# The expert tiles of a sorted mixture of experts: where the owner words are read, and which step takes the down product

## The chip, the cores and the metric

One core of one Trainium2 chip runs the whole program. The metric is the time of one execution in device microseconds; the number for a kernel is the median of its runs. Lower is better.

## What is computed

One transformer layer on x of 8 x 512 rows of 256 values, all in 32-bit floats: layer norm, latent attention with 16 heads, and beside it a mixture of 32 experts of which each row takes 6, plus a shared expert. Only the routed experts matter here:

```python
scores = jax.nn.sigmoid(x @ gate_w)
topk_w, topk_i = jax.lax.top_k(scores, TOP_K)
topk_w = topk_w / (jnp.sum(topk_w, axis=-1, keepdims=True) + 1e-20)
...
g = jnp.einsum('td,edf->tef', x, wg)
u = jnp.einsum('td,edf->tef', x, wu)
act = jax.nn.silu(g) * u
routed = jnp.einsum('tef,efd,te->td', act, wd, combine)
```

Here H is 256 values per row, an expert is 96 wide (FE), and there are NE = 32 experts.

## The kernel before

The program has stages one after the other: the latents and the first four batches' heads, in which GpSimd also scatters every row into the places of its six experts (`sorted_x`, rows sorted by expert); then the sorted experts; then the last four batches' heads, in which GpSimd gathers the experts' results (`sorted_y`) and adds them up. The change touches the middle stage alone, `sorted_tiles` (L1919).

The sorted rows are NTILE = 224 tiles of 128 rows, each of one expert. Which expert owns tile c stands in one byte on the chip; four such bytes are a word, and `words` (L1938) is that row of words. An engine that needs the owner of a tile loads the word into a register of its sequencer (`value_load`, L2006 on TensorE and L2094 on VectorE; with bounds, so register work and an assertion come behind each load), shifts and masks it, and makes an address of it. The owner picks the expert's weights for the up product (L2032), for the down product (L2050), and the column of the row's share that the activations are multiplied by (L2105).

The tiles run as a software pipeline. In step j each engine does one part for several tiles, in the order in which its own program lists them; the engines meet at semaphores, and a wait holds up everything behind it on that engine's sequencer. Up to 32 steps are one iteration i of a Python loop (ITER, NIT = 7), so everything is unrolled, but `read`, the words already loaded, starts empty in every iteration.

- TensorE, in step j: the two transposes of tile j (`xt_ps`, L2021; every second step a wait for the rows, `in_loaded`); the up product of tile j-1 (four instructions, L2032) behind a wait for its copied transpose (`xt_copied`); in every fourth step the load of the owner word for tiles j to j+3 (L2038); the turn, that is the transpose, of the activations of tile j-2 (L2042) behind a wait for `act_done`; the down product of tile j-3 (two instructions, L2050) behind waits for the turned activations (`at_copied`) and for the space in PSUM (`y_copied`, L2049). In the first steps of an iteration the words of the tiles before it are loaded again, ahead of the up product (L2026).
- ScalarE, in step j: copy of the transposes of tile j (L2065), silu of tile j-1 (L2070), copy of the down product of tile j-3 to `rows_out` (L2078).
- VectorE, in step j: gate times up times share for tile j-1 (L2107, `act_f`, `act_done`), then the copy of the turned activations of tile j-2 (L2112, `at`, `at_copied`).
- SyncE issues all transfers in one queue, for each pair r of tiles: in the first iteration the weights of the experts, chunk by chunk, in the second the loads for the last heads; then the store of pair r-2 (L1974) behind a wait for `y_copied`, and behind it the load of pair r+3 (L1970) behind a wait for `act_done`. `rows_in` has four buffers of a pair (AHEAD).

```python
sp.wait_ge(y_copied, 2 * r + 2)              # store(r), L1973
...
if r >= 2:
    store(r - 2)                             # L1986
if AHEAD <= r + AHEAD - 1 < NTILE // 2:
    load(r + AHEAD - 1, (d + AHEAD - 1) % AHEAD)
```

Of the kernel before, what the change touches and what calls it, by code (L numbers as in the profile page):

```python
# [10 lines left out]
ALU = mybir.AluOpType  # L11
# [3 lines left out]
P = 128  # L15
# [1903 lines left out]
def sorted_tiles(nc, ctx, sem, last, rope_dram, nqt_dram, kt_dram, nkv_dram, wq_dram, wvo_dram, done,  # L1919
# [13 lines left out]
    xt = [sb(f"xt_e{i}", [P, KC, P]) for i in range(2)]  # L1933
    hidden = [sb(f"hidden{i}", [P, FE]) for i in range(2)]
    act_f = [sb(f"act_f{i}", [P, FE]) for i in range(2)]
    at = [sb(f"at{i}", [FE, P]) for i in range(2)]
    ALL_LAST = sum((NE - 1) << 8 * k for k in range(4))
    words = expert_row[:].bitcast(I32)  # L1938

    xt_ps = [ps[:, i, 0:H] for i in range(2)]  # L1940
# [14 lines left out]
        for i in range(NIT):  # L1955
            body(i)

    def tile(i, j, lag):

        c = ITER * i + j - lag  # L1960
        return None if isinstance(c, int) and not 0 <= c < NTILE else c

    with nc.Block() as block:
        @block.sync
# [31 lines left out]
        @block.tensor  # L1996
        def _(pe):
            pe.wait_ge(expert_loaded, 16)

            def steps(i, js):  # L2000

                read = {}

                def read_experts(j):
                    first = ITER // 4 * i + j // 4
                    read[j // 4] = pe.value_load(words[0:1, bass.ds(first, 1)], min_val=0, max_val=ALL_LAST)  # L2006

                def expert_of(j):
                    if j // 4 not in read:
                        read_experts(j)  # L2010
                    return (read[j // 4] >> 8 * (j % 4)) & (NE - 1)

                for j in js:
                    par = j % 2
                    c = tile(i, j, 0)
                    if c is not None:
                        if par == 0:
                            pe.wait_ge(in_loaded[j // 2 % AHEAD], 16 * (PAIRS // AHEAD * i + j // (2 * AHEAD)) + 16)

                        for kc in range(KC):  # L2020
                            mm = pe.transpose(xt_ps[par][:, kc * P:(kc + 1) * P],  # L2021
                                              rows_in[j // 2 % AHEAD][:, par, kc * P:(kc + 1) * P], ident[:])
                        mm.then_inc(xt_ready, 1)
                    c = tile(i, j, 1)
                    if c is not None:
                        owner = expert_of(j - 1)  # L2026
                        pe.wait_ge(xt_copied, c + 1)
                        if c % EACH == 0 and c // EACH < weights.CHUNKS:

                            pe.wait_ge(chunk_loaded[c // EACH], 16 * (KC + 1))  # L2030
                        for kc in range(KC):
                            mm = pe.matmul(gu_ps[1 - par], xt[1 - par][:, kc, :],  # L2032
                                           wgu_sb[kc][:, bass.ds(owner, 1), :].rearrange("p a f -> p (a f)"),
                                           start=kc == 0, stop=kc == KC - 1)
                        mm.then_inc(gu_ready, 1)
                    if j % 4 == 0 and tile(i, j, 0) is not None:

                        read_experts(j)  # L2038
                    c = tile(i, j, 2)
                    if c is not None:  # L2040
                        pe.wait_ge(act_done, c + 1)
                        pe.transpose(at_ps[par], act_f[par][:], ident[:]).then_inc(at_ready, 1)  # L2042
                    c = tile(i, j, 3)
                    if c is not None:
                        owner = expert_of(j - 3)
                        pe.wait_ge(at_copied, c + 1)
                        if not (isinstance(c, int) and c < 2):

                            pe.wait_ge(y_copied, c - 1)  # L2049
                        pe.matmul(y_ps[1 - par], at[1 - par][:],  # L2050
                                  wd_sb[:, bass.ds(owner, 1), :].rearrange("p a h -> p (a h)"), start=True, stop=True)\
                          .then_inc(y_ready, 1)

            iterations(pe, lambda i: steps(i, range(ITER)))
            steps(NIT, range(3))

        @block.scalar
        def _(act):
            def steps(i, js):
                for j in js:  # L2060
                    par = j % 2
                    c = tile(i, j, 0)
                    if c is not None:
                        act.wait_ge(xt_ready, c + 1)
                        act.activation(xt[par][:].rearrange("p k t -> p (k t)"), xt_ps[par], ACT.Copy)\  # L2065
                           .then_inc(xt_copied, 1)
                    c = tile(i, j, 1)
                    if c is not None:
                        act.wait_ge(gu_ready, c + 1)
                        act.activation(hidden[1 - par][:], gu_ps[1 - par][:, 0:FE], ACT.Silu).then_inc(silu_done, 1)  # L2070
                    c = tile(i, j, 3)
                    if c is not None:
                        r = c // 2
                        act.wait_ge(y_ready, c + 1)
                        if c % 2 == 0 and r >= OUT:

                            act.wait_ge(out_stored[r % OUT], 16 * (r // OUT))
                        act.activation(rows_out[r % OUT][:, c % 2, :], y_ps[1 - par], ACT.Copy)\  # L2078
                           .then_inc(y_copied, 1)

            iterations(act, lambda i: steps(i, range(ITER)))
            steps(NIT, range(3))

        @block.vector
        def _(dve):
            dve.wait_ge(expert_loaded, 16)

            def steps(i, js):
# [12 lines left out]
                for j in js:  # L2101
                    par = j % 2
                    c = tile(i, j, 1)
                    if c is not None:
# [5 lines left out]
                    if c is not None:  # L2110
# [4 lines left out]
            steps(NIT, range(3))  # L2115


# [57 lines left out]
```

## Time and profile before

| what | us |
|---|---|
| median of 3 runs (1369.25 to 1371.03) | 1369.69 |
| the profiled execution, as timed | 1366.74 |
| its span, first to last instruction | 1365.0 |
| TensorE busy, whole span | 1272.1 (93%) |
| VectorE / ScalarE / GpSimd busy | 849.5 / 823.8 / 591.4 |
| the stage of the sorted experts, first transpose to the end of its last copy | 600.8 to 946 |
| mean granted TensorE clock, whole span | 0.977 |

PE is TensorE's matmul side and PEld its weight loads, which run beside the matmuls; DVE is VectorE, ACT ScalarE, POOL GpSimd, SP SyncE; a q behind a name is the engine's sequencer. Matmuls are pipelined and their ends are modelled, so that the starts of the matmuls, not their lengths, tell how fast TensorE goes on. Lengths in a timeline are from the first start to the last end of the instructions merged in a row. A number like L2032 is a line of the kernel.

### The profile page before, as it was taken

The numbers are of one execution on the slowest core, as the hardware profiler recorded it, in microseconds if no ns is written. First come the engines' busy times: TensorE is split into PE (matmuls) and PEld (weight loads), VectorE is DVE, ScalarE is ACT, GpSimd is POOL, SyncE is SP. The second block draws the span as 40 slices with busy tenths as digits, with TensorE's granted clock in tenths as the row PEclk, the third lists the DMA queues.
The fourth block names the chain that finished last, engine by engine and source line by source line (L and its number), as shares of the span: only waits on it lengthen the run. The fifth ranks groups of instructions, "written<-read, shape, count | busy, mean of one in ns | idle before, by whom it ended". The sixth has DMA issues, their size and how long they took to land. (4 is left out here: it accounts for less than half of the span.)

```text
span 1365.0 us, 24449 instructions
## 1 busy us (share of the span) xinstructions
PE 1272.1 (93%) x7193; PEld 937.3 (69%) x7193; DVE 849.5 (62%) x3207; ACT 823.8 (60%) x2294; POOL 591.4 (43%) x510
## 2 busy tenths in 40 slices
PE   4999859999999999979999999997999999999996
PEld 3566536667766766667788888886666766666764
DVE  4587678877787788713333333333787777777773
ACT  1455427776666677625556666664676677677672
POOL 1111107776765766610000000000888888888840
PEclk9899979999999999979999999999999999999998
DMA  9977664343366333349976666664666776766631
GB/s 351 389 286 279 239 242 136 130 133 131 129 233 229 128 125 125 105 156 326 341 228 187 188 186 187 190 182 137 104 127 107 139 129 114 137 125 131 121 66 47
DMA packets 158548, 240.32 MB, mean 176 GB/s; under 512 B 16406, under 2 KB 131286, under 8 KB 153558
## 3 DMA queue, kind: packets, MB, share of 16 engines
q1 hardware_dynamic: 110614, 174.77, 38.1%
q0 software_dynamic: 36864, 53.50, 18.8%
q10 hardware_dynamic: 10944, 10.49, 2.7%
q8 instruction: 64, 1.05, 0.3%
q14 instruction: 62, 0.51, 0.1%
HBM read 122.05 MB, written 116.65 MB: 175 GB/s over the span
## 5 line engine op out<-in xcount | busy, mean ns | idle before, releaser
L1562 POOL DMA_INDIRECT l_sums<-sorted_y,slot_no x192 | 303.2, 1579 | 421.2 <-DMA l_sums<-base_dram 363.0
L1095 POOL DMA_INDIRECT sorted_x<-f_xn_row,slot_no x192 | 201.3, 1049 | 49.2 <-issue 44.7
L1240 ACT ACTIVATE f_prob<-f_prob,f_negmax 128x512 f32<-128x512 f32 (+3 forms) x256 | 142.3, 556 | 124.9 <-DVE f_negmax L1314 123.5
L2107 DVE SCALAR_TENSOR_TENSOR act_f<-hidden,rows_in,ps 128x96 f32<-128x96 f32 x224 | 70.4, 314 | 229.9 <-ACT hidden L2070 229.9
L1713 ACT ACTIVATE l_prob<-l_prob,l_negmax 128x512 f32<-128x512 f32 (+3 forms) x256 | 141.9, 555 | 116.9 <-DVE l_negmax L1789 115.7
L2032 PE MATMUL ps<-wgu_sb,xt_e 128*128 x896 | 185.9, 330 | 0.5 <-issue 0.3
L1143 PE MATMUL ps<-kt_s,f_qt 128*128 128x512 f32 (+3 forms) x512 | 171.3, 447 | 8.1 <-DVE f_qt L1305 7.0
L1602 PE MATMUL ps<-l_kt,l_qt 128*128 128x512 f32 (+3 forms) x512 | 170.3, 447 | 5.1 <-DVE l_qt L1780 4.5
L1789 DVE CUSTOM_DVE_ANT_0 l_prob<-ps,mask_add 128x512 f32<-128x512 f32 (+3 forms) x256 | 121.0, 486 | 71.3 <-issue 70.0
L1314 DVE CUSTOM_DVE_ANT_0 f_prob<-ps,mask_add 128x512 f32<-128x512 f32 (+3 forms) x256 | 121.0, 486 | 70.7 <-issue 69.8
L2032 PEld LDWEIGHTS ps<-wgu_sb,xt_e 128*128 128x128 f32 x896 | 141.6, 192 | 2.9 <-issue 2.3
L2050 PE MATMUL ps<-wd_sb,at 96*128 x448 | 139.3, 392 | 1.0 <-issue 0.5
L2078 ACT ACTIVATE rows_out<-ps 128x256 f32<-128x256 f32 x224 | 86.0, 384 | 80.7 <-PE ps L2050 80.7
L1143 PEld LDWEIGHTS ps<-kt_s,f_qt 128*128 128x128 f32 x512 | 82.4, 191 | 47.2 <-DVE f_negmax L1314 13.7
L1602 PEld LDWEIGHTS ps<-l_kt,l_qt 128*128 128x128 f32 x512 | 82.5, 191 | 42.8 <-DVE l_negmax L1789 13.7
L2065 ACT ACTIVATE xt_e<-ps 128x256 f32<-128x256 f32 x224 | 84.6, 378 | 18.5 <-PE ps L2021 18.5
L2021 PE MATMUL ps<-ident,rows_in 128*128 128x128 f32 x448 | 87.1, 275 | 6.4 <-DMA rows_in<-sorted_x 3.6
L2070 ACT ACTIVATE hidden<-ps 128x96 f32<-128x96 f32 x224 | 56.3, 251 | 52.6 <-PE ps L2032 52.5
L2021 PEld LDWEIGHTS ps<-ident,rows_in 128*128 128x128 f32 x448 | 62.8, 142 | 31.2 <-DMA rows_in<-sorted_x 5.9
L1622 PE MATMUL ps<-ident,l_prob 128*128 128x128 f32 x640 | 80.4, 273 | 1.6 <-ACT l_prob L1713 1.6
L1163 PE MATMUL ps<-ident,f_prob 128*128 128x128 f32 x640 | 80.4, 273 | 1.4 <-ACT f_prob L1240 1.4
L1622 PEld LDWEIGHTS ps<-ident,l_prob 128*128 128x128 f32 x640 | 73.8, 141 | 8.1 <-ACT l_pt L1720 1.7
(192 smaller groups left out, 2554.4 us busy)
## 6 DMA issues: line engine op xcount, KB each, us to landing
sorted_x<-zeros SPq DMA_DIRECT2D x14, 2304.0 KB, 9.8
rows_in<-sorted_x SPq DMA_DIRECT2D x112, 288.0 KB, 3.1
sorted_y<-rows_out SPq DMA_DIRECT2D x112, 256.0 KB, 2.1
f_norms<-norm_dram SPq DMA_DIRECT2D x64, 128.0 KB, 3.0
l_norms<-norm_dram SPq DMA_DIRECT2D x64, 128.0 KB, 3.3
wgu_sb<-in_wgu SPq DMA_DIRECT2D x16, 384.0 KB, 5.4
x_in<-in_x SPq DMA_DIRECT2D x8, 512.0 KB, 10.3
xn_dram<-xn SPq DMA_DIRECT2D x8, 512.0 KB, 3.9
```

Of the source, the lines that this page charges most:

```text
L1095: pool.indirect_dma_start(sorted_x, bass.IndirectOffsetOnAxis(ap=slot_no[:, t, k:k + 1], axis=0), xn_row[buf][:], None).then_inc(scattered ...
L1143: mm = pe.matmul(s_ps[k % 2][:, 0:w], qt[g // 2 % 2][g % 2][:, n * P:w], kt_s[:, b, 0:w], start=True, stop=True)
L1240: act.activation(prob[:, i, qt, 0:w], prob[:, i, qt, 0:w], ACT.Exp, bias=negmax[:, i, qt:qt + 1], scale=-1.0, accum_out=rowsum[:, g // 2 % ...
L1314: dve.tensor_tensor_reduce(prob[:, i, qt, 0:w], s_ps[k % 2][:, 0:w], mask[:, S - w:S], -1.0, -MASKED, ALU.add, ALU.min, negmax[:, i, qt:qt ...
L1562: pool.indirect_dma_start(sums[n % NSUM][:, t, :], None, sorted_y, bass.IndirectOffsetOnAxis(ap=slot_no[:, TT * GROUPS[n] + t, k:k + 1], a ...
L1602: mm = pe.matmul(s_ps[k % 2][:, 0:w], qt[g // 2 % 2][g % 2][:, n * P:w], kt[b - HB][:, 0:w], start=True, stop=True)
L1622: mm = pe.transpose(pt_ps[:, at:at + P], prob[:, g % 2, qt_no, kt_no * P:(kt_no + 1) * P], ident[:])
L1713: act.activation(prob[:, i, qt, 0:w], prob[:, i, qt, 0:w], ACT.Exp, bias=negmax[:, i, qt:qt + 1], scale=-1.0, accum_out=rowsum[:, g // 2 % ...
L1789: dve.tensor_tensor_reduce(prob[:, i, qt, 0:w], s_ps[k % 2][:, 0:w], mask[:, S - w:S], -1.0, -MASKED, ALU.add, ALU.min, negmax[:, i, qt:qt ...
L2021: mm = pe.transpose(xt_ps[par][:, kc * P:(kc + 1) * P], rows_in[j // 2 % AHEAD][:, par, kc * P:(kc + 1) * P], ident[:])
L2032: mm = pe.matmul(gu_ps[1 - par], xt[1 - par][:, kc, :], wgu_sb[kc][:, bass.ds(owner, 1), :].rearrange("p a f -> p (a f)"), start=kc == 0, ...
L2050: pe.matmul(y_ps[1 - par], at[1 - par][:], wd_sb[:, bass.ds(owner, 1), :].rearrange("p a h -> p (a h)"), start=True, stop=True)\
```

## The change

The steps are no longer divided into iterations: one Python loop runs over all steps on each of the three engines, and the list of loaded words and the owners of the tiles live through the whole loop. A word is loaded in every fourth step as the last thing in the step, on TensorE and on VectorE, and without bounds. The down product takes tile j-4 (LAG) where it took tile j-3; the copy to `rows_out` on ScalarE moves with it. On TensorE the order in a step becomes: transposes of tile j, up product of tile j-1, down product of tile j-4, turn of the activations of tile j-2, load of the word. On VectorE the copy of the turned activations comes first in a step and the product second. `at` has three buffers where it had two, and TensorE's wait for `y_copied` is left only in the steps after the last up product. SyncE's program stays as it is.

```diff
@@ -1933,8 +1933,7 @@
     xt = [sb(f"xt_e{i}", [P, KC, P]) for i in range(2)]
     hidden = [sb(f"hidden{i}", [P, FE]) for i in range(2)]
     act_f = [sb(f"act_f{i}", [P, FE]) for i in range(2)]
-    at = [sb(f"at{i}", [FE, P]) for i in range(2)]
-    ALL_LAST = sum((NE - 1) << 8 * k for k in range(4))
+    at = [sb(f"at{i}", [FE, P]) for i in range(3)]
     words = expert_row[:].bitcast(I32)
 
     xt_ps = [ps[:, i, 0:H] for i in range(2)]
@@ -1955,10 +1954,17 @@
         for i in range(NIT):
             body(i)
 
-    def tile(i, j, lag):
-
-        c = ITER * i + j - lag
-        return None if isinstance(c, int) and not 0 <= c < NTILE else c
+    LAG = 4
+
+    def tile(c):
+
+        return c if 0 <= c < NTILE else None
+
+    def owner_of(eng, words_read, c):
+
+        if c % 4 == 0:
+            words_read.append(eng.value_load(words[0:1, bass.ds(c // 4, 1)]))
+        return (words_read[-1] >> 8 * (c % 4)) & (NE - 1)
 
     with nc.Block() as block:
         @block.sync
@@ -1996,123 +2002,81 @@
         @block.tensor
         def _(pe):
             pe.wait_ge(expert_loaded, 16)
-
-            def steps(i, js):
-
-                read = {}
-
-                def read_experts(j):
-                    first = ITER // 4 * i + j // 4
-                    read[j // 4] = pe.value_load(words[0:1, bass.ds(first, 1)], min_val=0, max_val=ALL_LAST)
-
-                def expert_of(j):
-                    if j // 4 not in read:
-                        read_experts(j)
-                    return (read[j // 4] >> 8 * (j % 4)) & (NE - 1)
-
-                for j in js:
-                    par = j % 2
-                    c = tile(i, j, 0)
-                    if c is not None:
-                        if par == 0:
-                            pe.wait_ge(in_loaded[j // 2 % AHEAD], 16 * (PAIRS // AHEAD * i + j // (2 * AHEAD)) + 16)
-
-                        for kc in range(KC):
-                            mm = pe.transpose(xt_ps[par][:, kc * P:(kc + 1) * P],
-                                              rows_in[j // 2 % AHEAD][:, par, kc * P:(kc + 1) * P], ident[:])
-                        mm.then_inc(xt_ready, 1)
-                    c = tile(i, j, 1)
-                    if c is not None:
-                        owner = expert_of(j - 1)
-                        pe.wait_ge(xt_copied, c + 1)
-                        if c % EACH == 0 and c // EACH < weights.CHUNKS:
-
-                            pe.wait_ge(chunk_loaded[c // EACH], 16 * (KC + 1))
-                        for kc in range(KC):
-                            mm = pe.matmul(gu_ps[1 - par], xt[1 - par][:, kc, :],
-                                           wgu_sb[kc][:, bass.ds(owner, 1), :].rearrange("p a f -> p (a f)"),
-                                           start=kc == 0, stop=kc == KC - 1)
-                        mm.then_inc(gu_ready, 1)
-                    if j % 4 == 0 and tile(i, j, 0) is not None:
-
-                        read_experts(j)
-                    c = tile(i, j, 2)
-                    if c is not None:
-                        pe.wait_ge(act_done, c + 1)
-                        pe.transpose(at_ps[par], act_f[par][:], ident[:]).then_inc(at_ready, 1)
-                    c = tile(i, j, 3)
-                    if c is not None:
-                        owner = expert_of(j - 3)
-                        pe.wait_ge(at_copied, c + 1)
-                        if not (isinstance(c, int) and c < 2):
-
-                            pe.wait_ge(y_copied, c - 1)
-                        pe.matmul(y_ps[1 - par], at[1 - par][:],
-                                  wd_sb[:, bass.ds(owner, 1), :].rearrange("p a h -> p (a h)"), start=True, stop=True)\
-                          .then_inc(y_ready, 1)
-
-            iterations(pe, lambda i: steps(i, range(ITER)))
-            steps(NIT, range(3))
+            read, owner = [], {}
+            for j in range(NTILE + LAG):
+                c = tile(j)
+                if c is not None:
+                    if c % 2 == 0:
+                        pe.wait_ge(in_loaded[c // 2 % AHEAD], 16 * (c // (2 * AHEAD)) + 16)
+
+                    for kc in range(KC):
+                        mm = pe.transpose(xt_ps[c % 2][:, kc * P:(kc + 1) * P],
+                                          rows_in[c // 2 % AHEAD][:, c % 2, kc * P:(kc + 1) * P], ident[:])
+                    mm.then_inc(xt_ready, 1)
+                c = tile(j - 1)
+                if c is not None:
+                    if c % EACH == 0 and c // EACH < weights.CHUNKS:
+
+                        pe.wait_ge(chunk_loaded[c // EACH], 16 * (KC + 1))
+                    pe.wait_ge(xt_copied, c + 1)
+                    for kc in range(KC):
+                        mm = pe.matmul(gu_ps[c % 2], xt[c % 2][:, kc, :],
+                                       wgu_sb[kc][:, bass.ds(owner[c], 1), :].rearrange("p a f -> p (a f)"),
+                                       start=kc == 0, stop=kc == KC - 1)
+                    mm.then_inc(gu_ready, 1)
+                c = tile(j - LAG)
+                if c is not None:
+                    if tile(j - 1) is None:
+                        pe.wait_ge(y_copied, c - 1)
+                    pe.wait_ge(at_copied, c + 1)
+                    pe.matmul(y_ps[c % 2], at[c % 3][:],
+                              wd_sb[:, bass.ds(owner[c], 1), :].rearrange("p a h -> p (a h)"), start=True, stop=True)\
+                      .then_inc(y_ready, 1)
+                c = tile(j - 2)
+                if c is not None:
+                    pe.wait_ge(act_done, c + 1)
+                    pe.transpose(at_ps[c % 2], act_f[c % 2][:], ident[:]).then_inc(at_ready, 1)
+                if tile(j) is not None:
+                    owner[j] = owner_of(pe, read, j)
 
         @block.scalar
         def _(act):
...
-                    c = tile(i, j, 3)
...
+            for j in range(NTILE + LAG):
...
+                c = tile(j - LAG)
...
         @block.vector
         def _(dve):
             dve.wait_ge(expert_loaded, 16)
-
-            def steps(i, js):
-
-                read = {}
-
-                def read_experts(j):
-                    first = ITER // 4 * i + j // 4
-                    read[j // 4] = dve.value_load(words[0:1, bass.ds(first, 1)], min_val=0, max_val=ALL_LAST)
-
-                def expert_of(j):
-                    if j // 4 not in read:
-                        read_experts(j)
-                    return (read[j // 4] >> 8 * (j % 4)) & (NE - 1)
-
-                for j in js:
-                    par = j % 2
-                    c = tile(i, j, 1)
-                    if c is not None:
-                        share = rows_in[(j - 1) // 2 % AHEAD][:, 1 - par, bass.ds(H + expert_of(j - 1), 1)]
-                        dve.wait_ge(silu_done, c + 1)
-                        dve.scalar_tensor_tensor(act_f[1 - par][:], hidden[1 - par][:], share,
-                                                 gu_ps[1 - par][:, FE:2 * FE], ALU.mult, ALU.mult).then_inc(act_done, 1)
-                    c = tile(i, j, 2)
-                    if c is not None:
-                        dve.wait_ge(at_ready, c + 1)
-                        dve.tensor_copy(at[par][:], at_ps[par]).then_inc(at_copied, 1)
-
-            iterations(dve, lambda i: steps(i, range(ITER)))
-            steps(NIT, range(3))
+            read, owner = [], {}
+            for j in range(NTILE + 2):
+                c = tile(j - 2)
+                if c is not None:
+                    dve.wait_ge(at_ready, c + 1)
+                    dve.tensor_copy(at[c % 3][:], at_ps[c % 2]).then_inc(at_copied, 1)
+                c = tile(j - 1)
+                if c is not None:
+                    share = rows_in[c // 2 % AHEAD][:, c % 2, bass.ds(H + owner[c], 1)]
+                    dve.wait_ge(silu_done, c + 1)
+                    dve.scalar_tensor_tensor(act_f[c % 2][:], hidden[c % 2][:], share,
+                                             gu_ps[c % 2][:, FE:2 * FE], ALU.mult, ALU.mult).then_inc(act_done, 1)
+                if tile(j) is not None:
+                    owner[j] = owner_of(dve, read, j)
 
 
 # ---- launch: one core; inputs and outputs as the reference has them ----
```

## Rows read from the trace of the kernel before

**Rows 1.** Stretches: length, busy us (count) of PE, PEld, DVE, ACT, POOL, clock, DMA share, GB/s.
```profile
600.80:652.00 51.20, 48.68 (x276) 41.60 (x277) 15.12 (x59) 29.25 (x92) 0.00 (x0) 0.93 0.91 297
...
702.30:946.00 243.70, 241.68 (x1453) 207.09 (x1451) 83.12 (x325) 147.18 (x485) 0.00 (x0) 1.00 0.61 184
```

**Rows 2.** Chain that ended last, behind the stage: start us, us, what.
```profile
948.75 3.74 DMA l_sums<-base_dram
```

**Rows 3.** Timeline of TensorE, three steps: start us, us, engine, line, operation, out<-in, count.
```profile
759.78 0.38 PE L2021 MATMUL ps<-ident,rows_in 128*128 128x128 f32 x2
...
760.76 0.60 PE L2050 MATMUL ps<-wd_sb,at 96*128 x2
761.20 0.38 PE L2021 MATMUL ps<-ident,rows_in 128*128 128x128 f32 x2
761.41 0.82 PE L2032 MATMUL ps<-wgu_sb,xt_e 128*128 x4
762.07 0.27 PE L2042 MATMUL ps<-ident,act_f 128*96 128x128 f32 x1
...
762.61 0.38 PE L2021 MATMUL ps<-ident,rows_in 128*128 128x128 f32 x2
...
763.48 0.27 PE L2042 MATMUL ps<-ident,act_f 128*96 128x128 f32 x1
763.68 0.69 PE L2050 MATMUL ps<-wd_sb,at 96*128 x2
764.21 0.38 PE L2021 MATMUL ps<-ident,rows_in 128*128 128x128 f32 x2
```

**Rows 4.** L2006 from 703.5 to 749: count, ns min/median/max, first and last start us.
```profile
L2006 PEldq TENSOR_LOAD <-expert_row x7: 590/601/603, 708.7 to 744.3; - x7
L2006 PEldq FUSED_REGOPS  x7: 151/151/151, 709.3 to 744.9; - x7
```

**Rows 5.** L2006 from 749.5 to 751.5, where an iteration begins.
```profile
L2006 PEldq TENSOR_LOAD <-expert_row x2: 301/306/311, 749.7 to 750.8; - x2
```

**Rows 6.** Timeline of TensorE over the first step of that iteration.
```profile
750.23 0.38 PE L2021 MATMUL ps<-ident,rows_in 128*128 128x128 f32 x2
...
752.47 0.38 PE L2021 MATMUL ps<-ident,rows_in 128*128 128x128 f32 x2
```

**Rows 7.** Timeline of TensorE, first transposes of tiles 64 and 223.
```profile
702.33 0.38 PE L2021 MATMUL ps<-ident,rows_in 128*128 128x128 f32 x2
...
940.42 0.38 PE L2021 MATMUL ps<-ident,rows_in 128*128 128x128 f32 x2
```

**Rows 8.** Timeline of ScalarE, VectorE and SyncE beside group 3.
```profile
760.85 0.25 ACT L2070 ACTIVATE hidden<-ps 128x96 f32<-128x96 f32 x1 [0.21 <-PE ps L2032]
...
761.39 0.38 ACT L2078 ACTIVATE rows_out<-ps 128x256 f32<-128x256 f32 x1 [0.29 <-PE ps L2050]
761.39 0.32 DVE L2107 SCALAR_TENSOR_TENSOR act_f<-hidden,rows_in,ps 128x96 f32<-128x96 f32 x1 [0.98 <-ACT hidden L2070]
...
761.80 0.36 SPq L1974 DMA_DIRECT2D sorted_y<-rows_out  x1
...
762.21 1.24 SPq L1970 DMA_DIRECT2D rows_in<-sorted_x  x1
```

**Rows 9.** L2006 from 657 to 665.
```profile
L2006 PEldq TENSOR_LOAD <-expert_row x2: 299/302/305, 658.5 to 664.1; - x2
```

**Rows 10.** L2094 from 703.5 to 749, VectorE's loads of the words.
```profile
L2094 DVEq TENSOR_LOAD <-expert_row x8: 301/304/315, 704.3 to 746.0; - x8
```

**Rows 11.** L2049, the wait for PSUM space on TensorE's sequencer.
```profile
L2049 PEldq EVENT_SEMAPHORE  x222: 51/51/51, 610.5 to 944.6; - x111
```

**Rows 12.** Waits from 600.8 to 702.3: who for what, us, times, longest.
```profile
PE ps L2021 <- DMA rows_in<-sorted_x: 3.6, 5, 1.4
```

**Rows 13.** Loads of rows, issue to landing, from 600 to 702.
```profile
DMA to landing us min/median/max: 2.9/4.6/8.7
```

**Rows 14.** The same from 702 to 946.
```profile
DMA to landing us min/median/max: 2.8/3.0/4.7
```

More of the change, by code:

```diff
@@ L2057, in _ @@
         @block.scalar
         def _(act):
-            def steps(i, js):
-                for j in js:
-                    par = j % 2
-                    c = tile(i, j, 0)
-                    if c is not None:
-                        act.wait_ge(xt_ready, c + 1)
-                        act.activation(xt[par][:].rearrange("p k t -> p (k t)"), xt_ps[par], ACT.Copy)\
-                           .then_inc(xt_copied, 1)
-                    c = tile(i, j, 1)
-                    if c is not None:
-                        act.wait_ge(gu_ready, c + 1)
-                        act.activation(hidden[1 - par][:], gu_ps[1 - par][:, 0:FE], ACT.Silu).then_inc(silu_done, 1)
-                    c = tile(i, j, 3)
[L2072 to L2079, printed above, removed]
@@ L2081, in _ @@
-            iterations(act, lambda i: steps(i, range(ITER)))
-            steps(NIT, range(3))
+            for j in range(NTILE + LAG):
+                c = tile(j)
+                if c is not None:
+                    act.wait_ge(xt_ready, c + 1)
+                    act.activation(xt[c % 2][:].rearrange("p k t -> p (k t)"), xt_ps[c % 2], ACT.Copy)\
+                       .then_inc(xt_copied, 1)
+                c = tile(j - 1)
+                if c is not None:
+                    act.wait_ge(gu_ready, c + 1)
+                    act.activation(hidden[c % 2][:], gu_ps[c % 2][:, 0:FE], ACT.Silu).then_inc(silu_done, 1)
+                c = tile(j - LAG)
+                if c is not None:
+                    r = c // 2
+                    act.wait_ge(y_ready, c + 1)
+                    if c % 2 == 0 and r >= OUT:
+                        act.wait_ge(out_stored[r % OUT], 16 * (r // OUT))
+                    act.activation(rows_out[r % OUT][:, c % 2, :], y_ps[c % 2], ACT.Copy).then_inc(y_copied, 1)
@@ L2086, in _ @@
             dve.wait_ge(expert_loaded, 16)
-            def steps(i, js):
-                read = {}
-                def read_experts(j):
-                    first = ITER // 4 * i + j // 4
-                    read[j // 4] = dve.value_load(words[0:1, bass.ds(first, 1)], min_val=0, max_val=ALL_LAST)
-                def expert_of(j):
-                    if j // 4 not in read:
-                        read_experts(j)
-                    return (read[j // 4] >> 8 * (j % 4)) & (NE - 1)
[L2101 to L2104, printed above, removed]
-                        share = rows_in[(j - 1) // 2 % AHEAD][:, 1 - par, bass.ds(H + expert_of(j - 1), 1)]
-                        dve.wait_ge(silu_done, c + 1)
-                        dve.scalar_tensor_tensor(act_f[1 - par][:], hidden[1 - par][:], share,
-                                                 gu_ps[1 - par][:, FE:2 * FE], ALU.mult, ALU.mult).then_inc(act_done, 1)
-                    c = tile(i, j, 2)
-                    if c is not None:
-                        dve.wait_ge(at_ready, c + 1)
-                        dve.tensor_copy(at[par][:], at_ps[par]).then_inc(at_copied, 1)
-            iterations(dve, lambda i: steps(i, range(ITER)))
-            steps(NIT, range(3))
+            read, owner = [], {}
+            for j in range(NTILE + 2):
+                c = tile(j - 2)
+                if c is not None:
+                    dve.wait_ge(at_ready, c + 1)
+                    dve.tensor_copy(at[c % 3][:], at_ps[c % 2]).then_inc(at_copied, 1)
+                c = tile(j - 1)
+                if c is not None:
+                    share = rows_in[c // 2 % AHEAD][:, c % 2, bass.ds(H + owner[c], 1)]
[4 more added lines that the diff above has]
+                    owner[j] = owner_of(dve, read, j)
 def kernel(**inputs):
```

## The prediction

> **What bounds the kernel now.** I read the busy time by stretch first, since the change touches one stage. From tile 64 on TensorE is busy 241.68 of 243.70 us and at the full of its two clock levels (1.00), while VectorE and ScalarE have room and the DMA share is 0.61 [rows 1]. So the stage goes at TensorE's pace. It hands over in full: the chain that ended last goes on behind it with loads for the next stage [rows 2], so that a us saved or lost in the stage is one in the total.
>
> A busy TensorE can still be held up, because the ends of its matmuls are modelled. The starts show it. Two steps run from 759.78 to 762.61, 1.415 us each; the next, which holds a load of the owner word, runs from 762.61 to 764.21, 1.60 [rows 3]. In an ordinary step the slots are 0.21 for the transposes, 0.66 for the up product, 0.44 for the down product and 0.10, the rest, for the turn; in the long one the down product starts 0.20 behind the turn and takes 0.53 [rows 3]. Behind the load in TensorE's sequencer stand the turn and the down product with their waits and register work, and they come too late. Where an iteration of 32 steps begins, a word is loaded twice, once ahead of the up product that needs it: that step takes 750.23 to 752.47, 2.24 us [rows 6], 0.82 over.
>
> How much is that in all? From tile 64 to tile 223 are 159 steps in 940.42 - 702.33 = 238.09 us [rows 7]; at 1.415 they would take 225.0. The excess is **13.1 us**: five first steps at 0.82 (4.1), and 9.0 over 35 other loads, 0.26 each. I take it as the most that the change can win there; the step itself cannot get shorter, as the same nine matmuls stay.
>
> **The new step.** I lay it out with the durations of rows 3 and 8, from the start of the transposes of tile j. TensorE: transposes 0, up product 0.21, down product 0.87, turn 1.31, next step 1.415. Who is late?
>
> - Up product: the transposes end at 0.38 [rows 3]; ScalarE starts 0.03 behind a matmul's end (760.76 + 0.60, then 761.39) and a copy of this shape takes 0.38 [rows 3, 8], so the copy is there at 0.8, and wanted at 1.6.
> - Down product: tile j-4 was turned two steps back and its copy has landed long before. TensorE's wait for PSUM space costs its sequencer 0.05 [rows 11] at a place where the sequencer waits anyway; gone, it gives nothing beyond the excess above. The third `at` buffer issues nothing.
> - Turn: here the chain is new. The turn ends at 1.31 + 0.27 = 1.58. VectorE now copies it first and only then makes the product of tile j-1. The product starts 0.29 after its release even when VectorE is idle (silu ends at 760.85 + 0.25 = 761.10, product at 761.39 [rows 8]); I take the same behind the copy, whose own run lies beside that register work. So it starts at 1.58 + 0.03 + 0.29 = 1.90, ends at 2.22, and TensorE's sequencer sees it at about 2.26, which is **0.85** in the next step. The turn it releases is due at 1.31. Every step has that to spare, but the sequencer stands at this wait until 0.85 in each, and what is queued behind it is the word's load in every fourth step, then the next transposes and up product.
>
> So the load starts at 0.85, and the next transposes' weights are wanted when the turn starts, at 1.31. With a handover of 0.04 the cover is **0.42 us**. The register work of the bounds is gone (0.15 and an assertion [rows 4]). On VectorE the product and copy leave more than half of a step free, so its loads (0.30 [rows 10]) cost nothing.
>
> **What does the load take there?** This decides. In the middle of the old step TensorE's loads take 0.59 to 0.60 [rows 4], seven of seven in that block; where an iteration begins, with TensorE in the turn and the down product, 0.30 and 0.31 [rows 5]; and twice at the old place, too, 0.30 [rows 9]. The trace shows no cause. Bounds: 0.30, wholly hidden, to 0.60, late by 0.18, plus about 0.05 since the up product's register work is then no longer ahead either. I take 0.30, because the new place (down product running, few instructions queued) is nearest to rows 5.
>
> The Trainium skill, DMA: Bandwidth & Descriptors, section Latency and other measured facts, gives a floor of about 600 ns for a `tensor_load`. As a floor this trace contradicts it: 0.30 in rows 5, 9 and 10. As what TensorE usually pays, rows 4 agree, and by it the first rival below would be the forecast.
>
> **The transfers.** A step more for the down product moves SyncE's queue. ScalarE's copy for a pair's second tile ends now 1.99 into its step (761.39 + 0.38 against 759.78) and the load behind the store is issued at 2.43 [rows 3, 8]. In the new order the down product ends at 0.87 + 0.60 = 1.47 of the following step, the copy at 1.88, so 3.30 counted from the same start: stores and loads go out **1.3 us later**. A load is wanted six steps (8.49) after the step's start, so its cover shrinks from 6.06 to 4.75. From tile 64 on landings take 3.0, at most 4.7 [rows 14]: covered. Before that, beside the expert weights and the last heads' loads, they take 4.6, up to 8.7 [rows 13], and TensorE waits for rows five times [rows 12]. If each of these grows by 1.3, it is 6.5; if none does, and this part's loads of words are hidden as well (14 at 0.19 and one first step at 0.82), it is -3.5. I take +1.3: the DMA share is 0.91 there [rows 1], so a delay passes through once and later landings are set by the transfers' own rate, which also eats what the hidden loads would win.
>
> **The end.** The last product now stands behind the copy of tile 222's turn, itself behind a down product: 0.44 + 0.27 + 0.03 = 0.74 after the last up product's slot, against 0.16 + 0.03 + 0.25 = 0.44 by silu today [rows 3, 8]. That is +0.3.
>
> **Sum.** -13.1 + 1.3 + 0.3 = **-11.5 us**. The profiled execution took 1366.74, 2.95 below the median; so 1355.2 for such an execution and 1358.2 as a median. With the bounds of the early part alone, -16.3 to -6.3: 1353.4 to 1363.4.
>
> **Rivals** (as medians).
>
> 1. *The load stays at 0.60 and a new wait takes the old one's place*: late by 0.23 in each of the 40 steps from tile 64 on that load a word, 9.2 us, so -2.3 and **1367.4**, no change to speak of. For it: 0.60 is TensorE's usual value [rows 4]; against: rows 5 and 9. It decides from a load of 0.42 on. If half of the loads are long: 1362.8.
> 2. *Slower: register work stays behind the load.* If taking the bounds away does not take away the 0.15 of register work [rows 4], because it also moves the word into place, a load of 0.60 and that work with a handover, 0.79, stand ahead of the next transposes: late by 0.37 + 0.05, 40 times, 16.8 us, so +5.3 and **1375.0**. The change then does less than it says. It is slower from 0.66 for load and work together. Against it: TensorE's other register instructions are short, so the 0.15 looks like the comparison itself.
>
> **Chances.** Forecast 0.52; half of the loads long 0.08; rival 1 0.28; rival 2 0.12. I count 0.2% (2.7 us) as what a measurement of this kernel tells from no change, so faster means below 1367.0. Forecast and half case are faster; rival 1 straddles that line and reaches 1372 with the early part's upper bound: most of it is no change. Faster 0.65, same 0.20, slower 0.15. The range goes from the forecast's lower end to rival 1 with its bounds, 1354 to 1372; the forecast alone would have 1353.4 to 1363.4.
>
> **What would show it.** Right: from tile 64 on every step at 1.415 whether it loads a word or not, no step over 2 us at an iteration's start, 56 loads instead of 63, TensorE's near 0.30, and no assertion. The load should start near 0.85 of its step; VectorE's product about 1.9 after its step's start. Wrong by rival 1: loads of 0.60 and every fourth step near 1.65, with the gap now ahead of the transposes. By rival 2: register work of L2006's kind behind each load. Wrong in the transfers: more than five waits for rows ahead of tile 64, or any behind it. If the turn's chain is longer than laid out, by over 0.4, every step grows and the time rises far above the range.

## The result, and the profile after

The changed kernel takes **1359.14 us** (median of 7 runs, 1357.99 to 1365.14) where the kernel before takes 1370.73 (7 runs, 1365.94 to 1373.47). The ratio is 0.9931, with a 95% interval of 0.991 to 0.9952: 9.5 us faster, between 6.6 and 12.3. The forecast was 1358.2.

The two profiled executions are 1365.0 and 1357.4 us long, 7.6 apart; that of before is one of its quicker ones. The stage begins at 600.8 in both. The busy time by stretch of the changed kernel, columns as in [rows 1], with its own end of the first 64 tiles:

```profile
600.80:652.00 51.20, 44.66 (x271) 38.63 (x271) 16.84 (x59) 29.98 (x90) 0.00 (x0) 1.00 0.92 291
652.00:706.30 54.30, 48.93 (x293) 41.86 (x293) 18.45 (x65) 31.73 (x98) 0.00 (x0) 1.00 0.86 297
706.30:938.10 231.80, 230.57 (x1456) 209.63 (x1454) 92.96 (x325) 156.83 (x486) 0.00 (x0) 1.00 0.65 194
```

The first transposes of tiles 64 and 223 in its timeline, which answer to [rows 7]:

```profile
706.34 0.38 PE L2013 MATMUL ps<-ident,rows_in 128*128 128x128 f32 x2
...
932.61 0.38 PE L2013 MATMUL ps<-ident,rows_in 128*128 128x128 f32 x2
```

From tile 64 on 238.09 us became 226.27: 11.8 won. The first 64 tiles took 702.33 - 600.8 = 101.5 and take 105.5: 4.0 lost. The rest is in the end of the stage: the next stage's first load is issued at 940.65 in the chain, where it was 948.75 [rows 2].

```profile
940.65 3.71 DMA l_sums<-base_dram
```

Where the 11.8 come from is seen in a step with a load (its transposes at 763.52) and the one behind it, which answer to [rows 3] and [rows 8]. TensorE and VectorE in the timeline:

```profile
762.10 0.38 PE L2013 MATMUL ps<-ident,rows_in 128*128 128x128 f32 x2
...
763.52 0.38 PE L2013 MATMUL ps<-ident,rows_in 128*128 128x128 f32 x2
...
764.00 0.32 DVE L2076 SCALAR_TENSOR_TENSOR act_f<-hidden,rows_in,ps 128x96 f32<-128x96 f32 x1
...
764.39 0.60 PE L2032 MATMUL ps<-wd_sb,at 96*128 x2
...
764.82 0.28 PE L2038 MATMUL ps<-ident,act_f 128*96 128x128 f32 x1
...
764.94 0.38 PE L2013 MATMUL ps<-ident,rows_in 128*128 128x128 f32 x2
```

Transposes at 762.10, 763.52 and 764.94: 1.42 with the load as without. The loads of the words by line, from 706.3 to 938, as [rows 4] and [rows 10], and that of this step:

```profile
L1966 PEldq TENSOR_LOAD <-expert_row x40: 297/302/592, 707.2 to 929.2; - x40
L1966 DVEq TENSOR_LOAD <-expert_row x40: 300/302/490, 708.3 to 930.6; - x40
...
L1966 PEldq TENSOR_LOAD <-expert_row x1: 299/299/299, 764.4 to 764.4; - x1
```

No register work and no assertion stand behind them any more. The loads of rows from 600 to 700, issue to landing, and TensorE's wait for them in the list of waits, as [rows 12] and [rows 13]:

```profile
PE ps L2013 <- DMA rows_in<-sorted_x: 10.1, 10, 1.7
```

```profile
DMA to landing us min/median/max: 2.9/5.1/8.2
```

Ten waits, 10.1 us, where there were five, 3.6. That is 6.5 more, of which the loads of words that are hidden in this part too win some back: 4.0 are left. The granted clock is no part of it; over the first stretch it is 1.00 here and was 0.93 [rows 1].

### The profile page after: what moved, and what is told of

It is laid out like the page before. It is cut to its first block and busy times, and to the rows that moved or that the text cites. A ratio compares the mean times of both kernels' runs of the same rounds, so it can differ in the third digit from the quotient of the medians.

```text
span 1357.4 us, 23936 instructions
## 1 busy us (share of the span) xinstructions
PE 1261.3 (93%) x7193; PEld 939.6 (69%) x7193; DVE 860.7 (63%) x3207; ACT 836.3 (62%) x2294; POOL 592.2 (44%) x510
## 5 line engine op out<-in xcount | busy, mean ns | idle before, releaser
L2071 DVE COPY at<-ps 96x128 f32<-96x128 f32 x224 | 64.3, 287 | 202.1 <-PE ps L2038 202.1
L2032 PE MATMUL ps<-wd_sb,at 96*128 x448 | 133.9, 380 | 0.0
L2013 PE MATMUL ps<-ident,rows_in 128*128 128x128 f32 x448 | 86.1, 274 | 13.3 <-DMA rows_in<-sorted_x 10.1
L2013 PEld LDWEIGHTS ps<-ident,rows_in 128*128 128x128 f32 x448 | 55.3, 140 | 37.5 <-DMA rows_in<-sorted_x 15.1
L2032 PEld LDWEIGHTS ps<-wd_sb,at 96*128 96x128 f32 x448 | 79.3, 191 | 0.6 <-issue 0.4
```

The costliest lines, as they stand in the source:

```text
L2013: mm = pe.transpose(xt_ps[c % 2][:, kc * P:(kc + 1) * P], rows_in[c // 2 % AHEAD][:, c % 2, kc * P:(kc + 1) * P], ident[:])
L2032: pe.matmul(y_ps[c % 2], at[c % 3][:], wd_sb[:, bass.ds(owner[c], 1), :].rearrange("p a h -> p (a h)"), start=True, stop=True)\
```

## The experiments

Each is compared with the kernel before on the same chip. The first number behind a name is the median, the next the ratio with its interval; then the first 64 tiles and tile 64 to 223 in the profiled execution.

```
before                    1367.5 to 1370.7                   101.5   238.1
changed                   1359.1   0.9931 (0.9910, 0.9952)   105.5   226.3
e1_bounds_back            1367.9   1.0007 (0.9991, 1.0024)   107.9   233.7
e2_only_no_bounds         1358.9   0.9940 (0.9927, 0.9954)   101.4   228.4
e6_only_once              1364.5   0.9969 (0.9957, 0.9982)   102.1   234.7
e7_turn_first             1361.3   0.9948 (0.9928, 0.9969)   104.9   225.7
e5_load_every_step        1361.1   0.9945 (0.9929, 0.9962)   109.1   228.2
e8_load_mid               1360.0   0.9932 (0.9911, 0.9952)   107.7   227.8
e3_lag_three              1352.4   0.9889 (0.9873, 0.9904)    99.0   225.8
e4_load_first             1352.6   0.9894 (0.9879, 0.9909)   100.3   225.7
e9_lag3_load_first        1370.2   1.0020 (1.0008, 1.0031)   103.6   239.9
e12_lag3_mid              1354.0   0.9891 (0.9870, 0.9912)   101.8   225.3
e10_lag3_load_first_mid   1351.6   0.9883 (0.9860, 0.9906)    99.1   225.2
```

**e1_bounds_back**: the changed kernel, bounds back.

```diff
-            words_read.append(eng.value_load(words[0:1, bass.ds(c // 4, 1)]))
+            words_read.append(eng.value_load(words[0:1, bass.ds(c // 4, 1)],
+                                             min_val=0, max_val=sum((NE - 1) << 8 * k for k in range(4))))
```

> The changed kernel with the bounds on the word's load back, nothing else. My theory: in the new place the load of 0.30 us has a cover of 0.42 us; the register work and the assertion that the bounds bring take some 0.3 us more, so the next transposes come about 0.2 us late in every fourth step: from the first transposes of tile 64 to those of tile 223 about 226.3 + 40 x 0.2 = 234 us, and the whole some 8 us above the changed kernel, near 1367. Rival A (the sequencer waits there anyway, the bounds cost nothing): 226 us and 1359. Rival B (with bounds behind it the load itself is 0.60 again): 0.5 late, 246 us, near 1379.

As the theory had it: 233.7 us and 1367.9. The loads stay short, the register work of 0.15 is back behind them (by line, from 708.5 to 942), and the timeline shows the transposes late:

```profile
L1966 PEldq TENSOR_LOAD <-expert_row x40: 295/300/588, 709.3 to 938.6; - x40
L1966 PEldq FUSED_REGOPS  x40: 151/151/151, 709.7 to 939.0; - x40
```

```profile
768.41 0.27 PE L2038 MATMUL ps<-ident,act_f 128*96 128x128 f32 x1
768.59 0.43 PE L2013 MATMUL ps<-ident,rows_in 128*128 128x128 f32 x2
768.86 0.86 PE L2023 MATMUL ps<-wgu_sb,xt_e 128*128 x4
769.56 0.60 PE L2032 MATMUL ps<-wd_sb,at 96*128 x2
```

From turn to transposes 0.18 instead of 0.11, from transposes to up product 0.27 instead of 0.21, from up product to down product 0.70 instead of 0.66: 0.17 here, and 7.4 / 40 = 0.19 as the mean over the 40 loads. With bounds, the whole change is worth nothing.

**e2_only_no_bounds**: the kernel before, bounds off both loads, nothing else.

```diff
-                    read[j // 4] = pe.value_load(words[0:1, bass.ds(first, 1)], min_val=0, max_val=ALL_LAST)
+                    read[j // 4] = pe.value_load(words[0:1, bass.ds(first, 1)])
...
-                    read[j // 4] = dve.value_load(words[0:1, bass.ds(first, 1)], min_val=0, max_val=ALL_LAST)
+                    read[j // 4] = dve.value_load(words[0:1, bass.ds(first, 1)])
```

> The kernel before, with the bounds taken off the loads of the words and nothing else moved. Theory (the price is the time from the load's start to the turn's release, 0.60 + 0.3 us of bounds against 0.8 us of cover in the old place): the ordinary loads are hidden too, though they still take 0.60; the first steps of an iteration stay long, by about 0.4 instead of 0.8. From tile 64 to tile 223 about 225.2 + 2 = 227 us against 238.1, the whole near 1360, most of what the change won. Rival (it is the new place that hides the load, and the bounds are of little weight): at least 235 us from tile 64 to 223, and the whole above 1366.

As the theory had it: 228.4 us, 1358.9. This one part does as well as the whole change. The first steps of an iteration are 0.37 over, and 30 of the 35 other steps with a load take 1.42, in the old order. And the loads still take 0.60 in the old place (by line, 704 to 749), hidden all the same, as the 0.8 us of cover that the theory reckons there would have it:

```profile
L2006 PEldq TENSOR_LOAD <-expert_row x8: 309/602/604, 708.5 to 748.2; - x8
```

**e6_only_once**: the kernel before, `read` kept over the iterations (`read[first]` for `read[j // 4]`, made once outside the steps, on both engines).

> The kernel before with one part alone: a word is loaded once and kept over the iterations (bounds and order as before). Theory: the first step of an iteration becomes like any other with a load, 0.25 us over instead of 0.8, so five times 0.55 less from tile 64 to tile 223: 235 to 236 us against 238.1, and 3 to 4 us in the whole, near 1364. Rival (the second load at the iteration's start was hidden): 238 us, no change.

As the theory had it, a little better: 234.7 us, ratio 0.9969. Three of the five first loads took only 0.31 to 0.36, and their steps stay at 1.42 where the theory had 0.25 over.

**e7_turn_first** and **e8_load_mid**: the changed kernel with the block of the turn moved ahead of that of the down product; and with the load of the word moved from the end of the step to behind the up product.

```diff
+                if tile(j) is not None:
+                    owner[j] = owner_of(pe, read, j)
                 c = tile(j - LAG)
...
-                if tile(j) is not None:
-                    owner[j] = owner_of(pe, read, j)
```

> The changed kernel with the turn of the activations ahead of the down product again (down product at tile j-4 and the load last, as changed). Theory: the place of the turn wins nothing by itself; the sequencer now stands at the turn's wait earlier (0.5 to 0.6 us into a step), the load starts earlier and has more cover. Steps from tile 64 on stay at 1.417 (225.5 to 226.5 us), stores and loads of rows go out 0.1 us later than in the changed kernel, first 64 tiles 104 to 107 us, the whole within 3 us of it. Rival (the turn last is what hides the load): steps with a load long again by 0.2, 233 us or more from tile 64 to 223.

> The changed kernel with the load of the word back behind the up product, the rest as changed. It asks what sets 0.30 against 0.60. If the place does (the up product just handed over, transposes running), most loads take 0.60 again; if not, 0.30. For the time both say the same: behind the up product the next work to be released is the down product, due 0.65 us after the up product begins, and the sequencer is there about 0.7 us early, so even 0.60 is hidden: 225.5 to 227 us from tile 64 to 223, the whole within 2 us of the changed kernel. Rival (a long load costs whatever the cover): 9 us more if the loads are 0.60.

Both leave the time alone within their intervals, 225.7 and 227.8 us from tile 64 on: neither the turn last nor the load last is what wins. The 227.8 lies above the 227 expected, and not because of the loads: TensorE's weight loads wait for rows behind tile 64 (707.8 to 935.6), which they do not in the changed kernel.

```profile
PEld ps L2013 <- DMA rows_in<-sorted_x: 2.7, 6, 0.6
```

e8 also answers its question against the place: back behind the up product the loads take 0.30 (by line, 707.8 to 935).

```profile
L1966 PEldq TENSOR_LOAD <-expert_row x40: 296/301/312, 707.7 to 931.2; - x40
```

**e5_load_every_step**: `if c % 4 == 0:` in `owner_of` made `if True:`.

> The changed kernel with a load of the word at the end of every step instead of every fourth, so 224 loads on each of the two engines instead of 56. Theory: a load of 0.30 us fits under the cover of 0.42 in each step by itself, so four times as many cost nothing or nearly so: tile 64 to 223 in 226 to 229 us, the whole 0 to 4 us above the changed kernel. Rival (each load costs TensorE some time in its place and the changed kernel pays it 56 times): with 0.1 us each, 120 more loads from tile 64 on cost 12 us, 238 us there and above 1370.

228.2 us: the load is hidden in each step, with 160 of them where there were 40; the median is 2 us up, within the intervals.

**e3_lag_three** (`LAG = 3` for `LAG = 4`) and **e4_load_first**:

```diff
-                    if r >= 2:
-                        store(r - 2)
                     if AHEAD <= r + AHEAD - 1 < NTILE // 2:
                         load(r + AHEAD - 1, (d + AHEAD - 1) % AHEAD)
+                    if r >= 2:
+                        store(r - 2)
```

> The changed kernel with the down product back at tile j-3 (everything else as changed, its turn still last in the step). Theory: the 4 us that the first 64 tiles lost (105.5 us against 101.5) come from the stores and the loads of rows behind them, issued 1.3 us later because the down product is a step later; a step earlier gives them back: 101 to 102 us for the first 64 tiles, ten waits for rows back to five or so, the rest as in the changed kernel (226 us), the whole 3 to 5 us below it, near 1355. Rival A (the loads of words no longer hide the transfers' own rate there, whenever they are issued): still 105 us, 1359. Rival B (the down product needs the later step): steps from tile 64 on longer than 1.417, the whole above 1362.

> The changed kernel with SyncE's load of rows ahead of the store of the same round (both waits as they are). Theory: the load then goes out when the product of the last tile of its buffer is done, 0.85 us into a step, some 2.8 us earlier than behind the store; the cover grows from 4.75 to 7.6 us, above most landings of the first 64 tiles (5.1 in the middle, up to 8.2), so these take 97 to 101 us instead of 105.5, and the whole is 5 to 8 us below the changed kernel, 1351 to 1354. Rival (the transfers' rate sets the first 64 tiles, DMA share 0.91): 104 us or more, and the whole within 2 us of 1359.

Both theories hold in kind, and e3 gives back more than its theory had (99.0 for 101 to 102, with eight waits for rows, not five): either way of issuing the loads of rows earlier brings the first 64 tiles from 105.5 to 99.0 and 100.3 us and the whole, by the ratios, 5 to 6 us below the changed kernel. Neither costs anything behind tile 64. These are single executions, but all kernels here agree: the five with the down product at tile j-4 and the store first take 104.9 to 109.1 for the first 64 tiles, the eight others 99.0 to 103.6. TensorE's waits for rows in the first 64 tiles, first for e3, then for e4:

```profile
PE ps L2013 <- DMA rows_in<-sorted_x: 4.2, 8, 1.0
```

```profile
PE ps L2013 <- DMA rows_in<-sorted_x: 5.4, 7, 1.5
```

**e9_lag3_load_first**: both edits together.

> Both transfers' edits together: the changed kernel with the down product at tile j-3 and SyncE's load of rows ahead of the store. Theory: the loads of rows now wait for the product alone, which the down product's step does not move; with loads first the earlier step changes the stores alone, so the two gains do not add up: first 64 tiles 98 to 100.5 us, the whole within 2 us of the better one of the two, 1350 to 1353 beside a kernel before of 1368. Rival (each edit takes a delay of its own away): 95 us for the first 64 tiles, near 1347.

A miss: 1370.2, slower than before. The first 64 tiles take 103.6, above the 98 to 100.5 expected, and tile 64 to 223 takes 239.9. The reason stands in the loads of the words (by line, 704 to 943) and in the timeline of a step with one:

```profile
L1966 PEldq TENSOR_LOAD <-expert_row x40: 297/832/872, 704.8 to 940.4; - x40
```

```profile
753.98 0.27 PE L2038 MATMUL ps<-ident,act_f 128*96 128x128 f32 x1
754.41 0.41 PE L2013 MATMUL ps<-ident,rows_in 128*128 128x128 f32 x2 [0.16 <-issue]
```

0.83 us on TensorE, and the transposes come 0.43 behind the turn instead of 0.11. Over the 40 loads the 14.7 us above e10 (below) are 0.37 each, near the 0.41 by which the length exceeds the cover. This kernel differs from e3 in the order of SyncE's two issues alone, and in e3 the loads take 0.30 (by line, 700 to 926):

```profile
L1966 PEldq TENSOR_LOAD <-expert_row x40: 296/301/485, 700.9 to 922.4; - x40
```

So the load's length depends on SyncE's issues. Two more kernels try that.

**e10_lag3_load_first_mid** and **e12_lag3_mid**: e9 and e3 with the load behind the up product, by the edit of e8.

> Both transfers' edits (down product at tile j-3, load of rows ahead of the store) with the load of the word behind the up product instead of last. With both edits and the load last its length was 0.83 us on TensorE and each cost 0.4. Theory: the length goes with the moment of SyncE's issues, so it will be another one 0.9 us earlier in the step; and behind the up product even 0.65 is covered. So tile 64 to 223 in 225.7 to 228 us against 239.9, first 64 tiles 97 to 101 us, the whole 1348 to 1354. Rival A (the two transfers' edits together lengthen the load wherever it stands, 0.84 again): 0.2 late each, 233 us. Rival B (the two issues together also slow something else than the load): over 230 us with loads of 0.30.

> The down product at tile j-3 and the load of the word behind the up product; SyncE as in the changed kernel. Theory: as the kernel with the down product at tile j-3 alone (the load was hidden there already): 225.7 to 227 us from tile 64 to 223, first 64 tiles 98.5 to 101.5 us, the whole 1350 to 1355. Rival (the first 64 tiles were quick there by luck of one execution): 104 us or more.

e10 is the quickest of all, 1351.6, with loads of 0.30 again and 225.2 us; 159 steps at 1.415 take 225.0. e12 has loads of 0.60, all hidden, and 225.3. These two, too, differ in SyncE's order alone. Against e3 (0.9889) neither is different beyond the intervals; all three beat the kernel before and the changed one, e12 the latter narrowly.

## Why the prediction was right, and where not

*The late part.* The mechanism held step by step: every step at 1.415 with a load or without, 56 loads, no assertion, VectorE's product 1.90 into its step (764.00 against 762.10; 1.90 was worked out), TensorE's load at 0.8 to 0.9 (764.4 against 763.52; 0.85). 13.1 us were to be won and 11.8 were; the most of the rest are two steps, 0.5 over each, with loads that started 0.36 late and took 0.58 and 0.59. In e3 the loads at the same tiles started as late and took 0.30, and cost 0.24 each. e1 confirms the cover of 0.42 from the other side: a load of 0.30 with 0.3 of bounds behind it is late by what it exceeds.

*What did it.* The prediction gave the gain to the new step as a whole. e2 and e6 part it: taking the bounds away is alone worth 9.7 us of the 13.1 from tile 64 on, and dropping the second loads alone 3.4; part of the two is in common, and both together in the old order were not run. The new order wins nothing by itself: most of e2's steps with a load take 1.42 without it, and with the down product's step (e3), the turn's place (e7) or the load's (e8) put back nothing is lost. VectorE's order was not put back by itself. By the theory of e2 the old place had 0.8 us of cover, which only load and bounds together exceed.

*The load's 0.30.* The value was right and its reason wrong, so that it came true is luck. I took 0.30 "because the new place (down product running, few instructions queued) is nearest to rows 5". But the load takes 0.30 in the old place in e8, 0.60 there in e2 and e12, and 0.83 in the new place in e9. The place of the load among TensorE's work doesn't set it; see the last section. Rival 1, a long load with its wait in the new place, is real: from e3 to e9 SyncE's order alone brings it about. The figure of 600 ns (the Trainium skill, DMA: Bandwidth & Descriptors, section Latency and other measured facts) is not a floor here: 38 of the changed kernel's 40 loads on TensorE from tile 64 on take 0.30 to 0.31.

*The transfers.* This term was mis-sized: +1.3, taken because "a delay passes through once and later landings are set by the transfers' own rate". Measured is +4.0, though the loads of words in that part were hidden as well. e3, which takes the delay of 1.3 us away and little else, gives back 6.5 us of the first 64 tiles, and the waits for rows go from 10.1 us to 4.2; e4 gives back 5.2. So the delay does not pass through once but is paid again at wait after wait, and a DMA share of 0.91 did not hide it. For the waits the bound of 6.5 was the better value; the hidden loads of words win some 2.5 back (99.0 in e3, 101.5 before), which leaves the 4.0. And the sign that the prediction named for this, more than five waits ahead of tile 64, is there.

*The end.* +0.3 was forecast; from the first transposes of tile 223 to the next stage's first load it is 8.33 before (940.42 to 948.75) and 8.04 after (932.61 to 940.65), so -0.3. I had not counted that the kernel before loads a word a last time in the step after tile 223 (at 941.3; the up product behind it starts at 942.27, 0.28 of it idle time).

*The sum.* -11.8 + 4.0 - 0.3 = -8.1 in the two profiled executions, 7.6 in their spans, where -11.5 was forecast. The interval of the runs, 6.6 to 12.3, holds both numbers, so the median alone (11.6 below) flatters the sum: that the forecast of 1358.2 came within 1 us of the median is partly luck. Rival 2, register work left behind the load, did not come about; e1 is that rival's kernel nearly, and it ends where the kernel before is, not 5.3 above, as its loads are 0.30.

## What to carry to other kernels

In these kernels a register load held up whatever was queued behind it for its own length (0.30 to 0.87 us) and the 0.3 of its bounds, less the cover at its place; take the bounds off or move the load only after working out the cover at its place, and leave room for a load two or three times as long. When a pipelined step is deferred, follow the queue that stores its result: here the loads of the next rows stood behind that store, and the deferral cost between a third and a half of what the rest won (by the ratios of e3 and of the changed kernel, 0.9889 and 0.9931, and by their profiled spans, 14.2 and 7.6 us below the kernel before). Moving loads ahead of stores, or deferring less, was worth 5 to 6 us; and two edits that each help can fall foul of a third thing that both move.

## What the runs showed of the hardware

The length of a register load goes with the moment of SyncE's last two transfer issues, not with what TensorE does. Two pairs of kernels whose SyncE order alone differs show it: e3 and e9, 0.30 and 0.83; e10 and e12, 0.30 and 0.60. SyncE's timeline beside a load of the changed kernel (the ordinary one at 764.4, 0.30, is shown above), and one that started late, behind a product of VectorE's that stood 0.34 for no reason that the profile shows:

```profile
764.02 0.36 SPq L1980 DMA_DIRECT2D sorted_y<-rows_out  x1
764.42 0.47 SPq L1976 DMA_DIRECT2D rows_in<-sorted_x  x1
```

```profile
712.21 0.29 DVE L2071 COPY at<-ps 96x128 f32<-96x128 f32 x1 [0.82 <-PE ps L2038]
712.84 0.32 DVE L2076 SCALAR_TENSOR_TENSOR act_f<-hidden,rows_in,ps 128x96 f32<-128x96 f32 x1 [0.34 <-issue]
```

```profile
712.50 0.36 SPq L1980 DMA_DIRECT2D sorted_y<-rows_out  x1
712.91 0.47 SPq L1976 DMA_DIRECT2D rows_in<-sorted_x  x1
```

```profile
L1966 PEldq TENSOR_LOAD <-expert_row x1: 584/584/584, 713.2 to 713.2; - x1
```

The same kernel, the same place: the load that starts at 764.36, with the store issued 0.3 us before and the rows' load just behind its start, takes 0.30; with 0.7 and 0.3, 0.58. e12 (timeline of SyncE, then the load by line) has 0.8 and 0.4, and 0.61:

```profile
713.84 0.36 SPq L1980 DMA_DIRECT2D sorted_y<-rows_out  x1
714.24 0.47 SPq L1976 DMA_DIRECT2D rows_in<-sorted_x  x1
```

```profile
L1966 PEldq TENSOR_LOAD <-expert_row x1: 607/607/607, 714.6 to 714.6; - x1
```

In the kernel before the issues lie 0.7 and 0.3 ahead of the load at 762.5 (761.80 and 762.21 in [rows 8]), with 0.54. In e9 they lie 1.4 and 1.0 ahead, the rows' load first, and it takes 0.84:

```profile
752.08 0.36 SPq L1976 DMA_DIRECT2D rows_in<-sorted_x  x1
752.48 0.47 SPq L1980 DMA_DIRECT2D sorted_y<-rows_out  x1
```

```profile
L1966 PEldq TENSOR_LOAD <-expert_row x1: 844/844/844, 753.5 to 753.5; - x1
```

VectorE's loads take 0.30 in most kernels, but not in all. In e7, with the store mostly 1.0 and the rows' load 0.6 ahead of them, their median is 0.54 (by line, 704.1 to 929.8), and in e4, with the rows' load first, 0.49 (700.2 to 926); both are hidden:

```profile
L1966 DVEq TENSOR_LOAD <-expert_row x40: 301/536/540, 705.7 to 927.6; - x40
```

```profile
L1966 DVEq TENSOR_LOAD <-expert_row x40: 302/490/554, 702.1 to 923.9; - x40
```

Taken over the loads of both engines in all these kernels from tile 64 to 219, where the store goes first and the rows' load right behind it, the medians go by how long ago that rows' load was issued:

```
rows' load issued before the word's load, us    loads   median us
0.1 behind its start to 0.0                     166     0.30
0.3 to 0.5                                      146     0.60
0.6                                              38     0.54
0.7                                              14     0.51
0.8                                               3     0.38
0.9                                               2     0.31
1.0 and more                                    468     0.30
```

Two of the 146 take 0.31, and eight of the 468 take 0.39 to 0.53; two at 0.2 took 0.32 and 0.36. With the rows' load first the pattern is another one (e9, e4). That the length follows the issues is shown by these runs; what in the transfers holds the load up is not. The pattern is no full rule either: ahead of tile 64, beside the last heads' transfers, the two loads of 0.30 in [rows 9] break it, and in e9 one load with the same distances as the long ones took 0.30 (at 795.6). The cause stays open.
